# Keys and mixed tokens stored token by token within a group of 16 buckets, instead of bucket by bucket

**Trace summary.** How to read it: one execution, slowest core, us unless ns; L and a number is a source line. 1 busy time by engine, 2 the same in 40 slices (tenths; PEclk the granted TensorE clock), 3 DMA queues, 4 the chain that set the end, 5 groups by cost and what they waited for, 6 DMA issues and landing times.

```text
span 1055.5 us, 32919 instructions
## 1 busy us (share of the span) xinstructions
PE 904.7 (86%) x11827; PEld 784.4 (74%) x11828; DVE 679.2 (64%) x2000; ACT 578.1 (55%) x1286; POOL 326.8 (31%) x282
## 2 busy tenths in 40 slices
PE   4989999999999999999999999668968878886850
PEld 3668878878788788788788786557967867886740
DVE  6673775865955956858659558456666656655626
ACT  3566666666666666666666666235535444543530
POOL 2420211202202202202112022010028777777771
PEclk9999999999999999999999999877989998999985
DMA  9500000000000000000000002031003232232337
GB/s 293 148 2 3 2 6 5 0 5 2 3 5 0 5 5 0 5 5 0 5 5 0 7 2 85 18 91 38 1 17 43 39 41 39 38 42 39 42 36 239
DMA packets 52994, 35.84 MB, mean 34 GB/s; under 512 B 8836, under 2 KB 48832, under 8 KB 52816
## 3 DMA queue, kind: packets, MB, share of 16 engines
q1 hardware_dynamic: 38304, 23.89, 7.5%
q0 software_dynamic: 12800, 9.83, 6.9%
q10 hardware_dynamic: 1840, 1.44, 0.5%
HBM read 21.69 MB, written 13.46 MB: 33 GB/s over the span
## 4 chain that ended last, share of the span: by engine, by line
PE 64%; DVE 14%; issue 7%; DMA 6%; ACT 5%; DVEq 4%; SPq 1%; POOL 0%; ACTq 0%; POOLq 0%
PE bank L1464 9%; PE bank L1535 7%; PE bank L1604 6%; PE bank L1613 5%; PE bank L1588 4%; PE bank L1523 4%; PE bank L1497 4%; PE bank L1567 3%; DMA ffn_sum<-Pe,scatter_at 3%; PE bank L1894 3%; PE bank L1905 3%; PE bank L1507 3%; DVEq L987 2%; ACT mixed_kv L1127 2%; DVE Mt L654 2%
## 5 line engine op out<-in xcount | busy, mean ns | idle before, releaser
L1127 ACT COPY mixed_kv<-bank 128x512 f32<-128x512 f32 x288 | 202.9, 769 | 86.2 <-PE bank L1523 36.9
L478 POOL TENSOR_TENSOR Pe<-smask,Sc 128x512 f32<-128x512 f32 x92 | 107.1, 1197 | 370.8 <-DVE Sc L685 370.8
L524 POOL DMA_INDIRECT ffn_sum<-Pe,scatter_at x72 | 119.0, 1652 | 36.1 <-DVE gather_at L996 14.6
L712 DVE TENSOR_TENSOR x<-bank,gates 128x256 f32<-128x256 f32 x16 | 6.8, 424 | 179.4 <-PE bank L1613 179.4
L1464 PE MATMUL bank<-split 128*128 128x256 f32 x768 | 112.5, 293 | 5.3 <-ACT mixed_kv L1127 5.3
L1464 PEld LDWEIGHTS bank<-split 128*128 128x128 f32 x768 | 96.4, 190 | 19.1 <-ACT mixed_kv L1127 8.1
L1351 ACT ACTIVATE mixed_kv<-bank,biasT 128x128 f32<-128x128 f32 x288 | 82.5, 368 | 51.0 <-PE bank L1894 50.0
L658 DVE TENSOR_REDUCE Sc<-Mt 128x32 f32<-128x512 f32 x96 | 99.4, 1078 | 0.0
L514 POOL DMA_INDIRECT Pe<-ffn_rows,gather_at x72 | 71.6, 995 | 86.9 <-DVE gather_at L996 65.2
L1535 PE MATMUL bank<-w_all,mixed_kv 128*64 128x64 f32 x1536 | 92.3, 222 | 0.0
L1532 PE MATMUL bank<-w_all,hT 128*64 128x512 f32 (+1 forms) x256 | 90.1, 487 | 0.0
(11 more groups left out here) (255 smaller groups left out, 1890.5 us busy)
## 6 DMA issues: line engine op xcount, KB each, us to landing
ffn_sum<-Pe SPq DMA_DIRECT2D x2, 2112.0 KB, 18.4
gates<-gate_rows SPq DMA_DIRECT2D x1, 2048.0 KB, 9.7
ffn_rows<-h_row SPq DMA_DIRECT2D x16, 128.0 KB, 1.9
w<-in_L_ffn_W_dram SPq DMA_DIRECT2D x1, 2048.0 KB, 8.1
h2T<-ffn_sum SPq DMA_DIRECT2D x4, 512.0 KB, 5.9
w<-ffn_sum SPq DMA_DIRECT2D x4, 512.0 KB, 6.0
out_dram<-x SPq DMA_DIRECT2D x4, 512.0 KB, 3.2
x<-in_L_attn_x_dram SPq DMA_DIRECT2D x2, 768.0 KB, 9.1
```

The costliest lines, as they stand in the source:

```text
L478: nc.gpsimd.tensor_tensor(*spread_of(j), ALU.mult).then_inc(p_ready, 1)
L524: nc.gpsimd.indirect_dma_start(sums_d[k % 2], bass.IndirectOffsetOnAxis(ap=scatter_at[:, k:k + 1], axis=0), y[k], None, compute_op=ALU.add ...
L1127: a.copy(out, in_).then_inc(act_evac, 1)
```

**Starting point.**

| what | before |
|---|---|
| median time of 3 runs (lowest to highest) | 1055.85 us (1055.29 to 1056.04) |
| time of the profiled execution | 1057.26 us |
| its span in the profile | 1055.5 us |
| busy TensorE matmul / weight load | 904.7 / 784.4 us |
| busy VectorE / ScalarE / GpSimd | 679.2 / 578.1 / 326.8 us |
| mean granted TensorE clock | 0.949 |
| one slot of the loop (first local scores at 303.35 and at 344.45 us) | 41.1 us |
| waits of TensorE's matmuls listed in one slot, 300 to 341 us | 0.9 us |

**Task.**

```python
q = _merge_heads(x @ w_q, h)                       # h = 16 heads of dh = 64
k, v = jnp.split(x @ w_kv, 2, axis=-1)
lq, sq = (q[:, :lh], q[:, lh:])                    # lh = 4 local heads; likewise k and v
...
dots = jnp.einsum('bnie,bnje->bnij', blq, blk)     # local: own bucket and both neighbours
attn = jax.nn.softmax(dots, axis=-1)
local_out = jnp.einsum('bnij,bnje->bnie', attn, blv)
...
feats = jnp.concatenate([bq.sum(2), bk.sum(2)], axis=-1)
R = softmax(relu(einsum('bud,bdv->buv', feats, W)))        # buckets x buckets
bk_r = jnp.einsum('buv,bvtd->butd', R, bk)         # mixed keys
bv_r = jnp.einsum('buv,bvtd->butd', R, bv)         # mixed values
bk2 = jnp.concatenate([bk_r, bk], axis=2)
bv2 = jnp.concatenate([bv_r, bv], axis=2)
dots2 = jnp.einsum('buie,buje->buij', bq, bk2) * dh ** (-0.5)
attn2 = jax.nn.softmax(dots2, axis=-1)
sink_out = jnp.einsum('buij,buje->buie', attn2, bv2)
out = concat(local_out, sink_out) @ w_out + b_out
...
x = x + ga * attention(h)      # h = modulated layernorm of x
x = x + gb * ffn(h)            # a routed feed-forward, not touched by the change
```

**Change tried.** The mixed tokens, the own tokens that feed the keys and values, and therefore the keys `K2` and the order of the values' rows, are kept token by token in a group (g t u) instead of bucket by bucket (g u t). For this ScalarE makes one more copy of the hidden tokens, `hTg`, and the two extra-precision parts `hT_hi` and `hT_lo` follow its order. Queries and local keys come out of the projection in that order too; VectorE (`queries_out`) and ScalarE (`local_keys`, now two copies) write them back in natural order. The last two evictions of the mixed tokens become two copies each. The sums over a bucket in `scores_out` now read consecutive elements, and the scores read the mixed and own keys as two runs of 64.

```diff
--- before.py
+++ after.py
@@ -147,6 +147,7 @@
         hm = mixed_kv[:, 0, :].rearrange("p (h n) -> p h n", h=SH)
         q_area = sb("q_area", [P, E * FC * D])
         Q2 = q_area[:, 0:HP * NT].rearrange("p (h n) -> p h n", h=HP)
+        hTg = q_area[:, HP * NT + 2 * NG * P:(HP + 1) * NT + 2 * NG * P]
         K2 = mixed_kv[:, 1, :].rearrange("p (h n) -> p h n", h=SP_)
         KL = sb("KL", [P, LP, NT + 2 * W])
         V2 = mixed_kv[:, 2, :].rearrange("p (g n) -> p g n", g=NG)
@@ -323,6 +324,9 @@
 
         hT_in = hT[:, W:W + NT]
 
+        def by_turn(buf):
+            return buf.rearrange("p (g t u) -> p t g u", g=NG, t=W)
+
         def slot_kinds(b):
 
             if not isinstance(b, int):
@@ -418,9 +422,9 @@
 
         def spread_of(j):
 
-            return (Pe[:, j, :].rearrange("p (x u j) -> p x u j", x=2 * NG, u=GU),
-                    smask[:, :].rearrange("p (x u j) -> p x u j", x=2 * NG, u=GU),
-                    Sc[:, j, :, :].rearrange("p g (s j) -> p (g s) j", j=W)[:, :, None, :].to_broadcast([P, 2 * NG, GU, W]))
+            return (Pe[:, j, :].rearrange("p (x u) -> p x u", u=GU),
+                    smask[:, :].rearrange("p (x u) -> p x u", u=GU),
+                    Sc[:, j, :, :].rearrange("p g x -> p (g x)")[:, :, None].to_broadcast([P, 2 * NG * W, GU]))
 
         EARLY = 2
 
@@ -454,11 +458,11 @@
             select(upper_incl[:, :], ones[:, :], [[1, P]], ALU.is_ge, 0.0, 0, -1)
             for half in range(2):
                 rows = slice(half * GQ, half * GQ + GQ)
-                m = smask[rows, :].rearrange("p (x u j) -> p x u j", x=2 * NG, u=GU)
+                m = smask[rows, :].rearrange("p (x u) -> p x u", u=GU)
                 lk = lmask[rows, :].rearrange("p (g k j) -> p g k j", g=NG, j=W)
 
-                select(m, m, [[0, 2 * NG], [-W, GU], [0, W]], ALU.is_ge, 0.0, 0, 1)
-                select(m, m, [[0, 2 * NG], [W, GU], [0, W]], ALU.is_ge, 0.0, W - 1, -1)
+                select(m, m, [[0, 2 * NG * W], [-W, GU]], ALU.is_ge, 0.0, 0, 1)
+                select(m, m, [[0, 2 * NG * W], [W, GU]], ALU.is_ge, 0.0, W - 1, -1)
 
                 select(lk, lk, [[0, NG], [W, GU + 2], [0, W]], ALU.is_ge, -BIG, W - 1, -1)
                 select(lk, lk, [[0, NG], [-W, GU + 2], [0, W]], ALU.is_ge, -BIG, 2 * W, 1)
@@ -616,7 +620,7 @@
             def low_part(n):
 
                 dve.wait_ge(hT_ready, n + 1)
-                v.tensor_tensor(hT_lo, hT_in, hT_hi.bitcast(F32), ALU.subtract).then_inc(hlo_ready, 1)
+                v.tensor_tensor(hT_lo, hTg, hT_hi.bitcast(F32), ALU.subtract).then_inc(hlo_ready, 1)
 
             def r_positive(use, bk):
 
@@ -655,8 +659,8 @@
                 if w > 0:
                     for s, (use, bk) in enumerate(uses):
                         dve.wait_ge(vec_evac, use + 1)
-                        v.tensor_reduce(Sc[:, 2 * (w - 1) + s, :, :].rearrange("p g (s j) -> p (g s) j", j=W),
-                                        Mt[:, s, :].rearrange("p (x u j) -> p x j u", x=2 * NG, u=GU), AX,
+                        v.tensor_reduce(Sc[:, 2 * (w - 1) + s, :, :].rearrange("p g x -> p (g x)"),
+                                        Mt[:, s, :].rearrange("p (x u) -> p x u", u=GU), AX,
                                         ALU.add).then_inc(s_compact, 1)
 
             sc_flat = Sc[:].rearrange("p h g k -> p (h g) k")
@@ -696,7 +700,8 @@
             def queries_out(k, use, bk):
 
                 dve.wait_ge(vec_full, use + 1)
-                v.tensor_copy(Q2[:, 2 * k:2 * k + 2, :].rearrange("p h n -> p (h n)"), bk[:, :]).then_inc(vec_evac, 1)
+                v.tensor_copy(Q2[:, 2 * k:2 * k + 2, :].rearrange("p h (g u t) -> p (h g) t u", g=NG, t=W),
+                              bk[:, :].rearrange("p (x t u) -> p x t u", t=W, u=GU)).then_inc(vec_evac, 1)
 
             def bias(b):
 
@@ -1140,7 +1145,8 @@
 
                 act.wait_ge(act_evac, turned)
                 a.copy(hT_in.rearrange("p (u t) -> p u t", t=W), hTt[:].rearrange("p t u -> p u t"))
-                a.copy(hT_hi.rearrange("p (u t) -> p u t", t=W), hTt[:].rearrange("p t u -> p u t")).then_inc(hT_ready, 1)
+                a.copy(by_turn(hTg[:, :]), hTt[:].rearrange("p t (g u) -> p t g u", g=NG))
+                a.copy(by_turn(hT_hi), hTt[:].rearrange("p t (g u) -> p t g u", g=NG)).then_inc(hT_ready, 1)
 
             def features(use):
                 for name, out, width in (("feat0", feats[:, 0:512], 512), ("feat1", feats[:, 512:SH * NU], SH * NU - 512)):
@@ -1157,7 +1163,11 @@
 
             def local_keys(use):
                 u, bk = use("KL")
-                evac(u, bk, KL[:, :, W:W + NT], bk[:, :].rearrange("p (h k) -> p h k", h=LP))
+                act.wait_ge(act_full, u + 1)
+                for h in range(LP):
+                    last = a.copy(KL[:, h, W:W + NT].rearrange("p (g u t) -> p g t u", g=NG, t=W),
+                                  bk[:, h * NT:(h + 1) * NT].rearrange("p (g t u) -> p g t u", g=NG, t=W))
+                last.then_inc(act_evac, 1)
 
             def r_turned(use):
                 for i, (h0, h1) in enumerate(((0, 4), (4, SP_))):
@@ -1166,13 +1176,15 @@
                     a.copy(sorts[:, h0 * P:h1 * P], bk[:, 0:(h1 - h0) * P]).then_inc(act_evac, 1)
 
             def mixed(use, parts):
-                out = hm.rearrange("p h (u t) -> p h t u", t=W)
+                out = hm.rearrange("p h (g t u) -> p h t g u", g=NG, t=W)
                 for k in parts:
                     u, bk = use(f"mix{k}")
                     if k < 4:
-                        evac(u, bk, out[:, 0:8, k, :], bk[:, :].rearrange("p (h u) -> p h u", h=8))
+                        evac(u, bk, out[:, 0:8, k, :, :], bk[:, :].rearrange("p (h g u) -> p h g u", h=8, g=NG))
                     else:
-                        evac(u, bk, out[:, 8:12, k - 4::2, :], bk[:, :].rearrange("p (t h u) -> p h t u", t=2, h=4))
+                        act.wait_ge(act_full, u + 1)
+                        a.copy(out[:, 8:12, k - 4, :, :], bk[:, 0:NT].rearrange("p (h g u) -> p h g u", h=4, g=NG))
+                        evac(u, bk, out[:, 8:12, k - 2, :, :], bk[:, NT:2 * NT].rearrange("p (h g u) -> p h g u", h=4, g=NG))
 
             def local_values(use):
                 for i in range(2):
@@ -1456,12 +1468,12 @@
                                      lhsT=feats[:, j * NU:(j + 1) * NU], rhs=sortw[:, j, :], start=True, stop=True)
                 last.then_inc(vec_full, 1)
 
-            def project(out, col, of_tokens=lambda h_: h_):
+            def project(out, col):
 
 
                 parts = ((w_lo, hT_hi), (w_hi, hT_lo), (w_hi, hT_hi))
                 for k, (w_, h_) in enumerate(parts):
-                    last = t_.matmul(out, lhsT=w_[:, col:col + P], rhs=of_tokens(h_), start=(k == 0),
+                    last = t_.matmul(out, lhsT=w_[:, col:col + P], rhs=h_, start=(k == 0),
                                      stop=(k == len(parts) - 1))
                 return last
 
@@ -1512,27 +1524,23 @@
 
                 o = open_a(*use(f"K2{j}"))
                 col = HD + (LH + 2 * j) * DH
-                project(o[:, :].rearrange("p (a c) -> p a c", a=2)[:, :, GQ:3 * GQ], col,
-                        lambda h_: h_.rearrange("p (a c) -> p a c", a=2))
+                project(o[:, 0:NT], col)
 
             def sorted_keys(j, use):
 
                 o = use(f"K2{j}")[1]
                 col = HD + (LH + 2 * j) * DH
                 for s in range(2):
-                    last = t_.matmul(o[s * DH:(s + 1) * DH, :].rearrange("p (a s c) -> p a s c", a=2, s=4)[:, :, 0:4:3, :],
-                                     lhsT=w_all[:, col + s * DH:col + (s + 1) * DH],
-                                     rhs=hm[:, 2 * j + s, :].rearrange("p (a s c) -> p a s c", a=2, s=2),
-                                     start=True, stop=True)
+                    last = t_.matmul(o[s * DH:(s + 1) * DH, NT:2 * NT], lhsT=w_all[:, col + s * DH:col + (s + 1) * DH],
+                                     rhs=hm[:, 2 * j + s, :], start=True, stop=True)
                 last.then_inc(act_full, 1)
 
             def value_part(o, g, h0, h1, at):
-                own, srt = GQ * (1 - g % 2), GQ * (g % 2)
                 col = 2 * HD + LH * DH
-                last = t_.matmul(o[own:own + GQ, at:at + (h1 - h0) * DH], lhsT=hT[:, W + GQ * g:W + GQ * (g + 1)],
+                last = t_.matmul(o[0:GQ, at:at + (h1 - h0) * DH], lhsT=hTg[:, GQ * g:GQ * (g + 1)],
                                  rhs=w_all[:, col + h0 * DH:col + h1 * DH], start=True, stop=True)
                 for j in range(h0, h1):
-                    last = t_.matmul(o[srt:srt + GQ, at + (j - h0) * DH:at + (j - h0 + 1) * DH],
+                    last = t_.matmul(o[GQ:P, at + (j - h0) * DH:at + (j - h0 + 1) * DH],
                                      lhsT=hm[:, j, GQ * g:GQ * (g + 1)], rhs=w_all[:, col + j * DH:col + (j + 1) * DH],
                                      start=True, stop=True)
                 return last
```

(6 more changed lines are left out.)

**After the run.** New time over old: 0.994, so faster.

| | before | after |
|---|---|---|
| median of 8 runs each (lowest to highest) | 1055.93 us (1054.70 to 1056.19) | 1048.75 us (1047.77 to 1053.09) |
| ratio, 95% interval | | 0.994 (0.9926 to 0.9953) |
| profiled execution | 1057.26 us | 1048.48 us |
| its span | 1055.5 us | 1046.7 us |
| busy VectorE / ScalarE | 679.2 / 578.1 us | 652.2 / 545.4 us |

The kernel became 0.6% faster. The time lies at the lower edge of the range; the likeliest case, no change, did not come.

The account below looks back on a forecast made before the run. TensorE was taken to bound the attention loop. 0.4 us per batch won at the keys (6 us over fifteen batches) was to be lost at the queries, VectorE's 0.8 us less and 0.8 us more cancelling: 1055 us, range 1049 to 1059.

Parts of the forecast that it names:

- the likeliest case, no change: Whole kernel: TensorE loses at the queries what it won at the keys, time stays 1055 us; chance 0.40.
- the loop's first wait: Attention loop, second key projection: TensorE waits for ScalarE's last mixed-token evictions, matmuls idle 0.31 us, weight loads 0.5 us.
- ScalarE's evictions: Last mixed-token evictions, written in runs of sixteen: about 1.6 us instead of 2.04 us, offering TensorE 0.4 us per batch.
- What TensorE won at the keys it was to lose to VectorE's chain: Last queries, 9 us after the keys: TensorE waits for VectorE's second query eviction, so the 0.4 us is lost again.
- The prices on VectorE: VectorE's chain: two compactions from 1.08 to about 0.68 us, two query evictions from 0.68 to about 1.08 us; sum zero.
- ScalarE's extra copies: Copies for the group order and local keys fall where ScalarE waits for TensorE; counted as nothing.
- a scattered write that costs little: VectorE's query evictions: if cheap, the whole 0.4 us per batch stays won, about 1049.5 us; chance of faster 0.37.

**Why the prediction was right on the loop's first wait and wrong on where the gain lies.**

**The main cause.** The largest part of the gain lies in the last two batches. Their six bucket sums each went from about 1.06 to 0.67 us, and TensorE has little to do beside them: in the last but one no bucket sorting, in the last no projections either. So VectorE's chain from scores to probabilities sets the time there. In the two profiles these batches went from 39.85 to 38.52 us and, up to the output projection, from 30.97 to 26.26 us, which is 6.0 of the 8.8 us between the spans. The medians of more runs give less: with the twelve sums of these two batches alone put back, the changed kernel took 1052.09 us instead of 1048.75 us; with these alone changed, the kernel before took 1052.33 us, against 1055.24 us beside it. That is about 3 of the 7.2 us. The loop's thirteen batches gave 2.2 us in the profiles; the remaining differences, ahead of the loop and behind the last batch, were not traced to a cause.

**The step that failed.** The prediction read one batch of the loop, found TensorE's matmuls waiting for only 0.9 of 41.1 us, and took that for the whole pipeline: only what shortens these waits was to count. It did not price the end of the pipeline. In the kernel before, the last but one batch and the last have these waits of TensorE:

```profile
639.70 1.10 PE L1567 MATMUL bank<-mixed_kv,q_area 64*64 64x128 f32 x32 [0.86 <-DVE Mt L654]
650.65 0.63 PE L1586 MATMUL bank<-ident,Lx 128*72 128x128 f32 x4 [0.97 <-DVE Lx L693]
689.57 1.92 PE L1586 MATMUL bank<-ident,Lx 128*72 128x128 f32 x8 [8.09 <-DVE Lx L693]
```

In the last batch TensorE waited 8.09 us in one piece for VectorE's softmax, and a sum shortened there can count in full: VectorE had 2.16 us less to do, and the stretch from the scores to the first transposes became 2.15 us shorter. With only the sums changed, the last but one batch went from 39.85 to 37.91 us, both times at a granted clock of 1.00.

**The part of it that is not sure.** How much the last batch gains depends on TensorE's clock. Its scores' stretch took 17.45 us in all three profiles with the old sums, although the last scores took 1.98 us at 1.2 GHz there instead of 1.10 us: the longer sums hid that. With the new sums it took 15.30 us in two profiles (mean granted clock 0.77 and 0.79), but 16.18 to 17.06 us in the other three (0.61 to 0.69), where the clock fell before the last scores had run. The weighted values behind it took 13.52 us before and 10.96 us after, because TensorE stood longer at 1.2 GHz in the one profile than in the other (granted clock 0.66 and 0.85 of 2.4 GHz), after a stretch in which it had been busy for only 4 to 5 of 15 to 17 us. With the old sums but new evictions of the mixed tokens the same stretch took 10.84 us. Up to the output projection the last batch took 28.3 to 31.0 us in the three profiles with the old sums and 26.3 to 28.4 us in the five with the new ones, 30.1 and 27.3 us in the mean. So of the 4.7 us between the two profiles about 2.7 us are the mean difference; the rest went with how long the lower clock lasted in the single execution.

**ScalarE's evictions: right, and better than the size given.** The mixed tokens' last evictions were put at 1.6 us instead of 2.04 us; they took 1.21 us, and TensorE's wait for them vanished.

**What TensorE won at the keys it was to lose to VectorE's chain: right.** The prediction had the gain of 0.4 us at the projections of the keys lost again at the last queries. With these evictions alone in the kernel before, a batch stayed at 41.12 us and the time at 1055.67 us: the wait of 0.3 us for ScalarE was gone, and one of 0.4 us for VectorE had come. It came at the turn of the local probabilities, which waits for VectorE's multiplication `Lx`, and not at the last queries right behind, where the prediction had it. The 0.4 us that the prediction read as the wait of the last queries in the kernel before stood ahead of other projections, and a gap of that size is there after the change too. With the queries copied plainly in the changed kernel, a batch fell from 40.93 to 40.57 us: the scattered write is what held TensorE at the last queries there.

**The prices on VectorE: right, but the sum was not zero.** A sum was put at 0.68 us and measured 0.68 us; a scattered copy was put at 1.08 us and measured 1.12 us. The Trainium skill ("SBUF — State Buffer", Door 1: The DMA port swizzle) says that accesses which stay within a 16-byte line run at full speed and that each one that crosses to a new line pays; four float32 are such a line. This case agrees in both directions: reading every fourth element costs 1.08 us against 0.68 us, writing so 1.12 us against 0.68 us. The prediction set two sums of 0.4 us less against two copies of 0.4 us more. What it missed is the multiplication between the two copies, which went from 1.32 to 1.00 us. It ended 2.69 us after GpSimd's spreading of the probabilities had started, before and after the change, so what the first scattered copy took longer was not added to the chain; only the second copy's 0.43 us was. The last queries started 0.38 us earlier in each batch instead of at the same time.

**ScalarE's extra copies cost nothing: right; the values were left out.** No wait shows ScalarE's extra copies. But the prediction did not count the values' matmuls at all: with own and mixed rows always in the same halves of the output they take 0.21 us longer a batch. With the halves changing again from group to group a batch of the changed kernel took 40.71 us instead of 40.93 us, and the kernel 1044.53 us, against 1055.68 us for the kernel before beside it. Of the 0.38 us won at the queries, 0.17 us a batch were left, 2.2 us over thirteen batches.

**What was luck.** The prediction tied a time of 1049.5 us to a scattered write that costs little. The time came out near it, at 1048.75 us, but the write cost 0.43 us; the time has other causes.

**What to carry to other kernels.**

A pipelined loop's last iterations can have another bottleneck than its middle: read the waits of the first and the last batch by themselves, since a change that does nothing in the middle can pay there in full. Follow a wait that is taken away to the next place where the two engines meet, and price that place with the same change. A layout moved to suit one engine's reads is paid for by some other engine's writes: here 0.4 us less per sum against 0.4 us more per copy. What a delay costs depends on what stands behind it: a copy ahead of an instruction that is held up anyway took 0.4 us longer and delayed nothing.

**What the runs showed of the hardware that was not expected.**

A VectorE instruction with two inputs in SBUF was held up beside GpSimd until a fixed point of GpSimd's work. VectorE's multiplication of 576 elements and GpSimd's six spreading instructions in the kernel before (start us, us; for GpSimd shortest, median and longest in ns):

```profile
320.95 1.32 DVE L693 TENSOR_TENSOR Lx<-Lx,l_inv 128x576 f32<-128x576 f32 x1
319.59 6.99 POOL L478 TENSOR_TENSOR Pe<-smask,Sc 128x512 f32<-128x512 f32 x6 [21.68 <-DVE Sc L685]
L478 POOL TENSOR_TENSOR Pe<-smask,Sc x6: 1055/1059/1577, 319.6 to 325.5; 128x512 f32<-128x512 f32 x6
```

And in the changed kernel:

```profile
320.05 1.00 DVE L697 TENSOR_TENSOR Lx<-Lx,l_inv 128x576 f32<-128x576 f32 x1
318.35 6.99 POOL L482 TENSOR_TENSOR Pe<-smask,Sc 128x512 f32<-128x512 f32 x6 [20.89 <-DVE Sc L689]
```

A subtraction of the same size takes 0.75 us while GpSimd rests. In every batch but the last of all eight profiles the multiplication ended 2.69 or 2.70 us after the first of GpSimd's six had started: from 1.36 us on it took 1.32 us (the kernel before; 1.33 us in the changed kernel with plain copies of the queries), from 1.69 us on 1.00 us (the changed kernel, also with the values' halves changing from group to group). GpSimd was held up as well: of its six the third, beside this multiplication, took 1.58 us and the fifth, beside a second one, 1.37 us, the others 1.06 us; in the one batch without the second multiplication the fifth took 1.05 us. The reduction over 576 elements, with one input, takes 0.72 to 0.74 us beside GpSimd and 0.74 to 0.75 us while it rests. GpSimd's operand pattern has no part in it: with the old pattern in the changed kernel the multiplication stayed at 1.00 us. The Trainium skill ("SBUF — State Buffer", Who interferes with whom) says that an instruction of VectorE with two SBUF inputs contends with GpSimd's reads and one with a single input doesn't; the numbers agree. The kernel without GpSimd's instructions was not run.
